# Two instructions of VectorE's per-tile program change places in a fused token-pooling, attention and mixture-of-experts kernel

## The chip, the cores and the metric

One core of one Trainium2 chip. The metric is the device time of one execution, in microseconds (us); lower is better. The kernel before took 865.73 us (median of three runs, 865.56 to 868.95).

## What is computed

The reference takes 64 sequences of 125 frames and 192 channels. It pools pairs of frames with a softmax over the two, which leaves 62 tokens for each sequence. Then comes attention with 12 heads whose scores are mixed across heads before the softmax and again behind it, and then a mixture of 16 experts with a shared branch. Both blocks have a layer norm ahead of them and a residual sum around them:

```python
h = _L0_tok_ref(x, w)                       # softmax pooling of frame pairs
h = h + _L0_attn_ref(_layernorm(h), ...)    # attn = softmax(mix(q k) + b_l); mix again; @ v; project
h = h + _L0_ffn_ref(_layernorm(h), ...)     # sigmoid gate, 496 tokens for each expert, plus shared branch
```

## The kernel before

Two sequences (124 tokens) make a tile; there are 32 tiles. The first stage, up to about 394 us, does everything as far as the second layer norm and the gate's scores. It is a software pipeline written out by hand: every engine runs `step(i, par)` for i from -3 to 34 (`pipeline` and the loops at L791, L1018 and L1534), and each step holds pieces of several tiles: the pooling and first layer norm of tile i+2, the queries, keys and values of tile i+1, the softmax of tile i, the output of attention of tile i-1, and the residual sum, second layer norm and gate of tile i-2. `live(i, off)` says whether tile i+off exists. Behind this stage come the search for each expert's tokens and the experts; the change does not touch them.

Each engine runs its instructions in the order in which they are written; between engines, and between dependent instructions of one engine, semaphores set the order. The steps' pieces that matter here, with their lines:

- TensorE (PE) makes the scores of tile i in two banks of 6 heads each. The first bank is complete with `other_scores` (L1360), the second with `main_scores(par, 1)` (L1349, second time). Late in each step it makes the gate's product of tile i-2 (L1512, recorded as L1330 `w_gate_sb`), which waits for `ks0_ready` (scaled keys, VectorE L904) among others; the first bank's scores of the next step follow behind it in its queue. It turns the row of the second layer norm (hn2) at L1451 and L1452, which wait for `hn2_ready`.
- VectorE (DVE) takes the negative maximum over the keys of each half of the heads (`greatest`, L918, writing `minus_max`), the residual sum `h_out` of tile i-2 (L944), its statistics (L947, then `variance`: L888, L890), a sum for the values (L959), the second half's difference of maximum and `b_l` (L967, `below`), the normalised row hn2 (L894 `row`, by `normalised`), and in `shifted` the bias (L926) and its addition to the second half's scores (L929). Behind the exponentials come their sums (L980), the reciprocal (L983), the probabilities (L986), the scaled keys of tile i+1 (L904), the pooling and first norm of tile i+2 (L997 to L890) and the scaled values (L380); the step ends with `hn` (L894 `hn`).
- GpSimd (POOL) makes the first half's bias from the first maximum (`first_bias`, L559 and L562), then the reciprocal root of the second norm's variance (`rstd2`, L572, waiting for L890's `var2_ready`), then the frame differences for TensorE (L582, `dT`) and for VectorE (L588, `diff`, which waits for a load), and the scaled keys and values (L550, L380).
- ScalarE (ACT) takes the first half's exponentials head by head (L708) as soon as POOL's bias is there, copies the turned hn2 (L731), and takes the second half's at once (L715), waiting for L929's `shift_ready`.

L894 `row` waits for `rstd2_ready`; L967 waits for the second maximum; L926 waits for L967.

Of the kernel before, what the change touches and what calls it, by code (L numbers as in the profile page):

```python
# [5 lines left out]
ALU = mybir.AluOpType  # L6
# [13 lines left out]
HEADS = 12  # L20
# [15 lines left out]
HALF = HEADS // 2  # L36
# [34 lines left out]
def count_ge(eng, sem, value):  # L71

    if isinstance(value, int) and value <= 0:
        return
    eng.wait_ge(sem, value)


def live(i, off):

    return not isinstance(i, int) or 0 <= i + off < TILES  # L80


def upto(t, off):

    if isinstance(t, int):
        return min(t + off + 1, TILES)
    return t + (off + 1)
# [15 lines left out]
def audio_tower(nc, xT, xp, w_tok, w_qkv, b_qkv, w_l, b_l, w_w, b_w, w_proj, b_proj,  # L103
# [4 lines left out]
    with ExitStack() as ctx:  # L108
        ctx.enter_context(nc.allow_non_contiguous_dma(reason="layout of small tables"))

        def sb(name, shape, dt=F32, scope=ctx):
            return scope.enter_context(nc.sbuf_tensor(name, shape, dt))

        def sem(name):
            return ctx.enter_context(nc.semaphore(name))
# [47 lines left out]
        bl_all = sb("bl_all", [SP_, HEADS], scope=att)  # L163
# [21 lines left out]
        below = [sb(f"below{b}", [SP_, HALF], scope=att) for b in range(2)]  # L185
        exp_bias = [sb(f"exp_bias{p}", [SP_, HEADS], scope=att) for p in range(2)]
        minus_max = [sb(f"minus_max{p}", [SP_, HEADS], scope=att) for p in range(2)]
# [95 lines left out]
        s_mm = sem("s_mm")  # L283
        max_ready = sem("max_ready")
        below0_ready = sem("below0_ready")
        below1_ready = sem("below1_ready")
# [8 lines left out]
        exp_done = sem("exp_done")  # L295
# [99 lines left out]
        def apart(eng):  # L395


            eng.sem_inc(own_waits[eng.engine], 1)
# [484 lines left out]
        def _(dve):  # L883
            def variance(stats, seq, n, var_ready):

                dve.wait_ge(seq, n)
                apart(dve)
                dve.bn_aggr(stats[:, 6:8], stats[:, 0:6]).then_inc(seq, 1)  # L888
                dve.wait_ge(seq, n + 1)
                dve.tensor_scalar(stats[:, 8:9], stats[:, 7:8], LN_EPS, None, ALU.add).then_inc(var_ready, 1)  # L890
# [25 lines left out]
            def greatest(p, b):  # L916

                dve.tensor_reduce(minus_max[p][:, HALF * b:HALF * (b + 1)],  # L918
                                  ps_s[b][0:SP_, 0:HALF * WIN].rearrange("p (g m) -> p g m", m=WIN),
                                  AX.X, ALU.max, negate=True).then_inc(max_ready, 1)  # L920

            def shifted(t, p):

                scores = ps_s[1][0:SP_, 0:HALF * WIN].rearrange("p (g m) -> p g m", m=WIN)
                dve.wait_ge(below1_ready, upto(t, 0))
                dve.tensor_tensor(exp_bias[p][:, HALF:HEADS], below[1][:], bl_all[:, HALF:HEADS],  # L926
                                  ALU.add).then_inc(bias1_ready, 1)
                dve.wait_ge(bias1_ready, upto(t, 0))
                dve.tensor_tensor(scores, scores, exp_bias[p][:, HALF:HEADS].unsqueeze(2)  # L929
                                  .to_broadcast([SP_, HALF, WIN]), ALU.add).then_inc(shift_ready, 1)  # L930

            def shared_act(n, b, p, f):
                dve.wait_ge(sh_silu, n + 1)
                dve.wait_ge(sh_u_mm, n + 1)

                dve.tensor_tensor(act_sh[p][:, f, :], silu[b][:], ps_u[b][:, 0:GT], ALU.mult).then_inc(sh_act, 1)

            def step(i, par):

                tr, m = i - 2, 3 * upto(i - 2, -1)  # L940
                h_out = h_all[:, bass.ds(tr, 1), :].rearrange("p a c -> p (a c)") if live(i, -2) else None
                if live(i, -2):
                    dve.wait_ge(r_mm, upto(tr, 0))
                    dve.tensor_tensor(h_out, h_out, ps_r, ALU.add).then_inc(res_seq, 1)  # L944
                    dve.wait_ge(res_seq, m + 1)
                    apart(dve)
                    dve.bn_stats(stats2[:, 0:6], h_out).then_inc(res_seq, 1)  # L947
                if live(i, 0):
                    t, p = i, par
                    dve.wait_ge(s_mm, 2 * upto(t, -1) + 1)  # L950
                    count_ge(dve, exp_done, upto(t, -2))
                    greatest(p, 0)
                if live(i, -2):
                    variance(stats2, res_seq, m + 2, var2_ready)
                if live(i, 1):

                    t, p = i + 1, (par + 1) % 2
                    dve.wait_ge(hnT_ready, upto(t, 0))
                    dve.tensor_reduce(hnT[p][0:HC, :, :, WIN], hnT[p][0:HC, :, :, 0:WIN], AX.X,  # L959
                                      ALU.add).then_inc(hsum_ready, 1)  # L960
                if i >= TILES and i < TILES + 2:
                    shared_act(i - TILES, i - TILES, 0, i - TILES)
                if live(i, 0):
                    dve.wait_ge(s_mm, 2 * upto(i, 0))
                    greatest(par, 1)
                    dve.wait_ge(max_ready, 2 * upto(i, 0))
                    dve.tensor_tensor(below[1][:], minus_max[par][:, HALF:HEADS], bl_all[:, HALF:HEADS],  # L967
                                      ALU.subtract).then_inc(below1_ready, 1)
                if live(i, -2):
                    count_ge(dve, hn2T_mm, upto(tr, -2))  # L970
                    if not (isinstance(tr, int) and tr < 2):
                        dve.wait_ge(row_stored[par], stored_of(tr, par, -2))
                    dve.wait_ge(rstd2_ready, upto(tr, 0))
                    normalised(row[par][:, 0:C], h_out, stats2, rstd2[par]).then_inc(hn2_ready, 1)
                if live(i, 0):
                    shifted(i, par)
                if live(i, 0):

                    dve.wait_ge(exp_done, upto(i, 0))
                    dve.tensor_reduce(ssum[par][:, HALF:HEADS], ps_s_both[:, 1], AX.X,  # L980
                                      ALU.add).then_inc(sum_ready, 1)
                    dve.wait_ge(sum_ready, upto(i, 0))
                    dve.reciprocal(ssum[par][:], ssum[par][:]).then_inc(recip_ready, 1)  # L983
                    dve.wait_ge(recip_ready, upto(i, 0))
                    count_ge(dve, pt_mm, upto(i, -2))
                    dve.tensor_tensor(prob[par][:, :, 0:WIN].rearrange("p (b g) m -> p b g m", b=2), ps_s_both,  # L986
                                      ssum[par][:].rearrange("p (b g) -> p b g", b=2).unsqueeze(3)
                                      .to_broadcast([SP_, 2, HALF, WIN]), ALU.mult).then_inc(prob_ready, 1)
                if live(i, 1):
                    scaled_keys(i + 1, (par + 1) % 2)  # L990

                tp, n = i + 2, 4 * upto(i + 2, -1)
                h_in = h_all[:, bass.ds(tp, 1), :].rearrange("p a c -> p (a c)") if live(i, 2) else None
                if live(i, 2):
                    dve.wait_ge(diff_ready, upto(tp, 0))
                    dve.wait_ge(pool_tanh, upto(tp, 0))
                    dve.scalar_tensor_tensor(out=ps_pool, in0=ps_pool, scalar=1.0, in1=diff[par][:],  # L997
                                             op0=ALU.add, op1=ALU.mult).then_inc(pool_seq, 1)
                    dve.wait_ge(pool_seq, n + 1)
                    dve.scalar_tensor_tensor(out=h_in, in0=ps_pool, scalar=0.5, in1=xp_in[par][:, 1, :],  # L1000
                                             op0=ALU.mult, op1=ALU.add).then_inc(pool_seq, 1)
                    dve.wait_ge(pool_seq, n + 2)
                    apart(dve)
                    dve.bn_stats(stats1[:, 0:6], h_in).then_inc(pool_seq, 1)  # L1004
                    variance(stats1, pool_seq, n + 3, var1_ready)
                if live(i, 1):
                    t, p = i + 1, (par + 1) % 2
                    dve.wait_ge(v1_ready, upto(t, 0))
                    if isinstance(t, int) and t == 0:
                        dve.wait_ge(mix_out_loaded, 16 * 3)  # L1010
                    count_ge(dve, o_mm, upto(t, -2))
                    scale_values(dve, p, 1, ps_v1).then_inc(vs1_ready, 1)
                if live(i, 2):
                    count_ge(dve, hnT_mm, upto(tp, -2))
                    dve.wait_ge(rstd1_ready, upto(tp, 0))
                    normalised(hn[par][:], h_in, stats1, rstd1[par]).then_inc(hn_ready, 1)
# [769 lines left out]
```

## Time and profile before

| | |
|---|---|
| median of three runs | 865.73 us (865.56 to 868.95) |
| the profiled execution's own time | 863.99 us |
| its span, first to last instruction | 861.9 us |
| busy: PE / DVE / ACT / POOL | 95% / 77% / 50% / 52% |
| instructions on DVE | 1437 |
| granted TensorE clock, mean | 0.994 |

Times in the rows below are from the span's start. A busy PE is a row of pipelined matmuls and no sign that PE sets the pace; which engine does is read from the chain of waits, stage by stage.

### The profile page before, as it was taken

What the parts mean: (1) busy time and instruction counts of PE and PEld (TensorE: products, weight loads), DVE (VectorE), ACT (ScalarE), POOL (GpSimd) and SP (SyncE); (2) the same over time, 40 slices, a digit from 0 to 9 for tenths busy, and PEclk for the clock granted to TensorE, in tenths of its full rate; (3) what the DMA queues carried; (4) which work ended last, traced back from release to release, by engine and by line L of the source; (5) the groups of instructions that cost most, each with busy time, mean ns of one, the idle gap of its engine ahead of it and who ended that gap; (6) DMA issues with size and microseconds to landing.
All of it is one profiled execution on the core that took longest, in us unless ns stands there. A gap on an engine that the chain in (4) does not pass through costs nothing.

```text
span 861.9 us, 16266 instructions
## 1 busy us (share of the span) xinstructions
PE 817.4 (95%) x4994; PEld 616.8 (72%) x4994; DVE 662.8 (77%) x1437; ACT 435.2 (50%) x1260; POOL 444.7 (52%) x453
## 2 busy tenths in 40 slices
PE   8999999999999999989999998999999999999993
PEld 6666666666666666645555767888888888888883
DVE  3888888888898888846877448887777888888852
ACT  2666666666666666631111144555555555555530
POOL 3556555555555556420000132777766777767754
PEclk9999999999999999999999999999999999999998
DMA  4711111111111111000010065666666666666432
GB/s 94 177 49 39 44 48 46 46 47 46 46 43 43 43 45 37 10 15 24 22 33 24 21 167 120 139 139 140 139 140 149 143 148 143 147 144 142 90 29 23
DMA packets 70926, 68.61 MB, mean 80 GB/s; under 512 B 34573, under 2 KB 58894, under 8 KB 70863
## 3 DMA queue, kind: packets, MB, share of 16 engines
q1 hardware_dynamic: 29490, 54.82, 23.1%
q0 software_dynamic: 40960, 12.99, 10.7%
q8 instruction: 32, 0.52, 0.3%
q14 instruction: 32, 0.25, 0.1%
q10 hardware_dynamic: 412, 0.02, 0.0%
HBM read 55.08 MB, written 12.44 MB: 78 GB/s over the span
## 4 chain that ended last, share of the span: by engine, by line
PE 51%; DVE 29%; issue 11%; ACT 4%; DMA 2%; POOL 1%; POOLq 0%; DVEq 0%; SPq 0%; ACTq 0%
PE bank L1330 28%; PE bank L1690 8%; DVE ks L904 5%; PE bank L1692 4%; PE bank L1374 3%; DVE vs L380 3%; DVE minus_max L918 2%; DVE ssum L980 2%; DVE prob L986 2%; ACT bank L715 2%; PE bank L1368 2%; PE bank L1644 2%; PE bank L1336 1%; DVE row L894 1%; DVE stats L1004 1%
## 5 line engine op out<-in xcount | busy, mean ns | idle before, releaser
L653 POOL DMA_INDIRECT out_h<-base,idx_s x64 | 141.8, 2216 | 78.1 <-DVE base L1253 47.0
L834 ACT ACTIVATE silu<-bank 128x496 f32<-128x496 f32 x96 | 56.3, 586 | 126.8 <-PE bank L1330 126.2
L1261 DVE TENSOR_TENSOR act_sh<-silu,bank 128x496 f32<-128x496 f32 x96 | 64.3, 670 | 59.2 <-PE bank L1330 50.4
L1690 PE MATMUL bank<-w_down,act_hi 128*124 128x384 f32 x360 | 103.1, 356 | 2.0 <-DVE base L1253 2.0
L1692 PE MATMUL bank<-w_down,act_lo 128*124 128x192 f32 x360 | 90.3, 251 | 0.0
L634 POOL DMA_INDIRECT xg<-rows_scratch,idx_g x56 | 73.9, 1320 | 29.4 <-issue 27.8
L1330 PE MATMUL bank<-x_hi,w_hi 128*128 128x496 f32 x192 | 75.6, 394 | 1.2 <-issue 1.2
L1330 PE MATMUL bank<-x_hi,w_lo 128*128 128x496 f32 x192 | 74.6, 389 | 0.0
L1330 PE MATMUL bank<-x_rem,w_hi 128*128 128x496 f32 x192 | 74.2, 387 | 0.0
L1330 PE MATMUL bank<-x_lo,w_hi 128*128 128x496 f32 x192 | 74.2, 386 | 0.0
L1330 PE MATMUL bank<-x_rem,w_lo 128*128 128x496 f32 x192 | 73.8, 384 | 0.0
L841 ACT CAST act_hi<-act_sh 128x496 fp32r<-128x496 f32 x96 | 57.7, 601 | 27.5 <-DVE act_sh L1261 27.5
L708 ACT ACTIVATE bank<-bank,exp_bias 126x62 f32<-126x62 f32 x192 | 55.2, 289 | 32.1 <-POOL exp_bias L562 32.0
L1483 PE MATMUL bank<-vs,probT 128*64 128x192 f32 (+1 forms) x768 | 69.4, 330 | 0.0
L380 POOL TENSOR_TENSOR vs<-v_sb,mix_out 128x1152 f32<-128x1152 f32 x32 | 68.9, 2153 | 0.0
L1690 PEld LDWEIGHTS bank<-w_down,act_hi 128*124 128x124 f32 x360 | 66.3, 184 | 2.8 <-DVE base L1253 2.3
L1692 PEld LDWEIGHTS bank<-w_down,act_lo 128*124 128x124 f32 x360 | 67.5, 187 | 0.5
L1268 DVE TENSOR_TENSOR act_lo<-act_sh,act_hi 128x496 fp32r<-128x496 f32 x96 | 64.6, 673 | 4.3 <-ACT act_hi L841 0.9
L618 POOL DMA_INDIRECT xg<-rows_scratch,idx_all x8 | 10.6, 1326 | 105.2 <-issue 105.2
L1195 DVE TENSOR_TENSOR w_lo<-raw_in,w_hi 128x768 fp32r<-128x768 f32 x64 | 60.7, 952 | 3.1 <-ACT w_hi L809 3.1
L1483 PEld LDWEIGHTS bank<-vs,probT 128*64 128x64 f32 (+1 forms) x768 | 51.1, 136 | 14.3 <-issue 7.2
L1330 PEld LDWEIGHTS bank<-hnT,w_qkv_sb 96*128 96x128 f32 (+1 forms) x384 | 45.3, 190 | 18.7 <-ACT hnT L722 18.7
(182 smaller groups left out, 1946.5 us busy)
## 6 DMA issues: line engine op xcount, KB each, us to landing
raw_in<-in_w_main SPq DMA_DIRECT2D x16, 768.0 KB, 5.6
raw_in<-in_w_rem SPq DMA_DIRECT2D x32, 384.0 KB, 7.2
raw_down<-in_wd SPq DMA_DIRECT2D x16, 576.0 KB, 5.0
xT_in<-in_xT SPq DMA_DIRECT2D x32, 186.0 KB, 2.4
xp_in<-in_xp SPq DMA_DIRECT2D x32, 186.0 KB
rows_scratch<-row SPq DMA_DIRECT2D x32, 100.8 KB
out_h<-base SPq DMA_DIRECT2D x8, 372.0 KB
out_h<-base,idx_s POOLq DMA_INDIRECT x64, 7.0
```

Of the source, the lines that this page charges most:

```text
L380: return eng.tensor_tensor(vs[p][:, s, 0:PAIRS, :].rearrange("p j (g d) -> p j g d", d=HD), values.rearrange("p (g d) -> p g d", d=HD).uns ...
L634: pool.indirect_dma_start(out=xg[p][:, j, :], out_offset=None, in_=rows_dram, in_offset=bass.IndirectOffsetOnAxis(ap=idx_g[p][:, j:j + 1]. ...
L653: pool.indirect_dma_start(out=out_rows, out_offset=bass.IndirectOffsetOnAxis(ap=idx_s[p][:, j:j + 1].bitcast(U32), axis=0), in_=yo[p][:, j ...
L834: nc.scalar.activation(silu[f % 2][:], ps_g[f % 2][:, 0:CAP], ACT.Silu).then_inc(silu_ready, 1)
L841: nc.scalar.copy(act_hi[p][:, f, :], act_full[f % 2]).then_inc(act_hi_ready, 1)
L1195: dve.tensor_tensor(w_lo[p][:, m, half, :], raw_in[:, m, half, :], w_hi[p][:, m, half, :].bitcast(F32), ALU.subtract).then_inc(w_lo_ready, 1)
L1261: dve.tensor_tensor(act_full[f % 2], silu[f % 2][:], ps_u[f % 2][:, 0:CAP], ALU.mult).then_inc(act_ready, 1)
L1268: dve.tensor_tensor(act_lo[p][:, f, :], act_full[f % 2], act_hi[p][:, f, :].bitcast(F32), ALU.subtract).then_inc(act_lo_ready, 1)
L1330: ins = nc.tensor.matmul(out, lhsT, rhs, start=(n == 0), stop=(n == len(pairs) - 1))
L1483: ins = nc.tensor.matmul(ps_o[at, :], probT[p][:, j, at], vs[p][:, s, j, :], start=(j == 0), stop=(j == PAIRS - 1))
L1690: nc.tensor.matmul(ps_y[j % 2][0:SLOTS, 0:2 * C], act_hi[p][:, f, slots], w_down[p][:, f].rearrange("p a c -> p (a c)"), start=(f == 0), s ...
L1692: ins = nc.tensor.matmul(ps_y[j % 2][0:SLOTS, C:2 * C], act_lo[p][:, f, slots], w_down[p][:, f, 0, :], start=False, stop=(f == FC_EXP - 1))
```

## The change

Two moves inside VectorE's `step`; no instruction is added, removed or resized, and no other engine's program changes. First, the first half's maximum, with its two waits, goes from behind the statistics' L947 to ahead of the residual sum L944. Second, the wait for the second maximum and the difference L967 go from ahead of the hn2 row (L894) to behind it.

```diff
+                if live(i, 0):
+                    t, p = i, par
+                    dve.wait_ge(s_mm, 2 * upto(t, -1) + 1)
+                    count_ge(dve, exp_done, upto(t, -2))
+                    greatest(p, 0)
                 if live(i, -2):
                     dve.wait_ge(r_mm, upto(tr, 0))
                     dve.tensor_tensor(h_out, h_out, ps_r, ALU.add).then_inc(res_seq, 1)
                     dve.wait_ge(res_seq, m + 1)
                     apart(dve)
                     dve.bn_stats(stats2[:, 0:6], h_out).then_inc(res_seq, 1)
-                if live(i, 0):
-                    t, p = i, par
-                    dve.wait_ge(s_mm, 2 * upto(t, -1) + 1)
-                    count_ge(dve, exp_done, upto(t, -2))
-                    greatest(p, 0)
                 if live(i, -2):
                     variance(stats2, res_seq, m + 2, var2_ready)
...
                     greatest(par, 1)
-                    dve.wait_ge(max_ready, 2 * upto(i, 0))
-                    dve.tensor_tensor(below[1][:], minus_max[par][:, HALF:HEADS], bl_all[:, HALF:HEADS],
-                                      ALU.subtract).then_inc(below1_ready, 1)
                 if live(i, -2):
...
                     normalised(row[par][:, 0:C], h_out, stats2, rstd2[par]).then_inc(hn2_ready, 1)
                 if live(i, 0):
+                    dve.wait_ge(max_ready, 2 * upto(i, 0))
+                    dve.tensor_tensor(below[1][:], minus_max[par][:, HALF:HEADS], bl_all[:, HALF:HEADS],
+                                      ALU.subtract).then_inc(below1_ready, 1)
                     shifted(i, par)
```

## Rows read from the trace of the kernel before

**Rows 1.** The page's chain that ended last, share of the span by engine.

```profile
PE 51%; DVE 29%; issue 11%; ACT 4%; DMA 2%; POOL 1%; POOLq 0%; DVEq 0%; SPq 0%; ACTq 0%
```

**Rows 2.** Timeline of DVE, one step: start, length, engine, line, operation, tiles, idle before.

```profile
192.12 0.55 DVE L980 TENSOR_REDUCE ssum<-bank 126x6 f32<-126x372 f32 x1 [0.63 <-ACT bank L715]
...
193.81 1.70 DVE L904 TENSOR_TENSOR ks<-bank,mix_in 128x1488 f32<-128x1488 f32 x1
...
198.69 0.35 DVE L944 TENSOR_TENSOR h_all<-h_all,bank 124x192 f32<-124x192 f32 x1
...
199.46 0.53 DVE L918 TENSOR_REDUCE minus_max<-bank 126x6 f32<-126x372 f32 x1
199.90 0.17 DVE L888 BATCH_NORM_AGGREGATE stats<-stats 124x2 f32<-124x6 f32 x1
...
201.06 0.69 DVE L967 TENSOR_TENSOR below<-minus_max,bl_all 126x6 f32<-126x6 f32 x1
201.67 0.37 DVE L894 TENSOR_SCALAR row<-h_all,stats,rstd 124x192 f32<-124x192 f32 x1
...
203.33 0.55 DVE L980 TENSOR_REDUCE ssum<-bank 126x6 f32<-126x372 f32 x1 [0.63 <-ACT bank L715]
```

**Rows 3.** Chain of waits in that step: start, length, what.

```profile
201.14 0.53 issue
```

**Rows 4.** Timeline of POOL, the same step.

```profile
200.51 0.55 POOL L572 TENSOR_TENSOR rstd<-stats,minus_half 124x1 f32<-124x1 f32 x1
201.02 0.70 POOL L582 TENSOR_TENSOR dT<-xT_in 96x248 f32<-96x248 f32 x1
202.80 0.60 POOL L588 TENSOR_TENSOR diff<-xp_in 124x192 f32<-124x192 f32 x1 [1.07 <-DMA xp_in<-in_xp]
```

**Rows 5.** Timeline of DVE in an early step, without L582 beside L967.

```profile
23.63 0.17 DVE L967 TENSOR_TENSOR below<-minus_max,bl_all 126x6 f32<-126x6 f32 x1
23.83 0.17 DVE L926 TENSOR_TENSOR exp_bias<-below,bl_all 126x6 f32<-126x6 f32 x1
...
25.15 0.55 DVE L980 TENSOR_REDUCE ssum<-bank 126x6 f32<-126x372 f32 x1 [0.56 <-ACT bank L715]
```

**Rows 6.** Timeline of DVE, steps 29 and 30, which have no L582.

```profile
349.34 0.55 DVE L980 TENSOR_REDUCE ssum<-bank 126x6 f32<-126x372 f32 x1 [0.95 <-ACT bank L715]
...
360.40 0.55 DVE L980 TENSOR_REDUCE ssum<-bank 126x6 f32<-126x372 f32 x1 [0.95 <-ACT bank L715]
```

**Rows 7.** Timeline of all engines, end of step 30 and step 31.

```profile
362.09 1.70 DVE L904 TENSOR_TENSOR ks<-bank,mix_in 128x1488 f32<-128x1488 f32 x1
...
364.05 0.67 PE L1330 MATMUL bank<-w_gate_sb,hn2T 128*124 128x16 f32 x4 [0.30 <-DVE ks L904]
...
367.19 0.55 DVE L918 TENSOR_REDUCE minus_max<-bank 126x6 f32<-126x372 f32 x1 [0.73 <-PE bank L1360]
...
368.77 2.15 POOL L380 TENSOR_TENSOR vs<-v_sb,mix_out 128x1152 f32<-128x1152 f32 x1
...
368.94 2.09 DVE L894 TENSOR_SCALAR row<-h_all,stats,rstd 124x192 f32<-124x192 f32 x1 [0.25 <-POOL rstd L572]
...
370.96 0.20 DVE L926 TENSOR_TENSOR exp_bias<-below,bl_all 126x6 f32<-126x6 f32 x1
...
372.33 0.55 DVE L980 TENSOR_REDUCE ssum<-bank 126x6 f32<-126x372 f32 x1 [0.59 <-ACT bank L715]
...
374.16 0.86 PE L1491 MATMUL bank<-ident,prob 126*128 126x126 f32 x6 [0.54 <-DVE prob L986]
```

**Rows 8.** Timeline of PE, the gate's product in the step of Rows 2.

```profile
195.76 0.67 PE L1330 MATMUL bank<-w_gate_sb,hn2T 128*124 128x16 f32 x4
```

**Rows 9.** Timeline of DVE and POOL, step 32: residual sum to rstd2, nothing between.

```profile
376.64 0.35 DVE L944 TENSOR_TENSOR h_all<-h_all,bank 124x192 f32<-124x192 f32 x1 [2.54 <-PE bank L1330]
...
377.86 0.15 DVE L890 TENSOR_SCALAR stats<-stats 124x1 f32<-124x1 f32 x1
...
378.10 0.55 POOL L572 TENSOR_TENSOR rstd<-stats,minus_half 124x1 f32<-124x1 f32 x1 [6.74 <-DVE stats L890]
```

## The prediction, on record before the run

> **What bounds the kernel now.** I read the page first: the chain that ended last gives PE 51% and DVE 29% of the span [rows 1], but that is a mean over stages, so the next view is the chain inside the stage that the change touches, up to about 394 us. There the chain runs down VectorE's own list in almost every piece of a step. So I read VectorE's timeline for one step: from one L980 to the next are 11.21 us (192.12 to 203.33), and VectorE stands idle in it once, 0.63 us ahead of L980, waiting for ScalarE's L715 [rows 2]. The step repeats with almost no variation: 26 steps (i = 3 to 28) look like this one.
>
> One piece of that step is odd. L967 handles 6 numbers in each partition, as L926 does, and yet stands for 0.69 us [rows 2], where it took 0.17 in an early step [rows 5]; the chain books 0.53 us of it as time in which nothing shown was waited for [rows 3]. POOL's timeline has the cause: L582 runs from 201.02 to 201.72 [rows 4], L967 starts 0.04 behind its start and ends at 201.75, 0.03 behind its end. In all 26 steps L967 is 0.68 to 0.69 long; in the six without L582 beside it, it is not. So L967, which reads two tensors in SBUF, is held while POOL's instruction runs, and everything behind it on VectorE is held too. Steps 29 and 30, without L582, are 11.06 long (349.34 to 360.40), with 0.95 idle ahead of L980 [rows 6]: there the first half's exponentials set the end, so being rid of the hold alone is worth 0.15 a step at most while the first maximum stays where it is.
>
> **The change, part by part.** Nothing is added, removed or resized, so only waits can move. I follow the new order from one L980 to the next.
>
> To the new place of the first maximum. VectorE reaches it where L944 stands now, 6.57 behind L980 (198.69 - 192.12) [rows 2]. But it needs the first bank's scores. In step 31 this wait shows: L904 starts at 362.09, PE's gate product at 364.05 is released by it, and L918 starts at 367.19, released by the scores [rows 7]. L904 to gate is 1.96 there, and 1.95 in the ordinary step (193.81 to 195.76) [rows 2, 8], so PE hangs on the scaled keys there too, and the scores come 5.10 behind L904's start (367.19 - 362.09). With 1.69 from L980 to L904 [rows 2] that makes 6.79: the first maximum waits 0.22 at its new place. In the present order the residual sum and L947 fill that time.
>
> From the first maximum to rstd2. The next instruction starts 0.44 behind a maximum (199.46 to 199.90) [rows 2]. Residual sum, bn_stats, aggregate, variance and POOL's reaction are then one dependent row with nothing between, as in step 32: L944 to L572 is 1.46 (376.64 to 378.10) [rows 9]. In the present order L918 filled the gap behind L947, so the statistics lose cover as well. L572 starts at 6.79 + 0.44 + 1.46 = 8.69 behind L980; now it is at 8.39 (200.51 - 192.12) [rows 2, 4].
>
> From rstd2 to the second exponential. The row of hn2 cannot start before L572 (0.55 long) has ended, but POOL starts L582 0.51 behind L572's start (200.51 to 201.02) [rows 4]. So L582 is always under way when the row may start. Step 31 shows what the row does then: it started 0.17 behind POOL's L380 and took 2.09 us, not 0.37, and the next instruction began 0.04 behind L380's end (370.92 to 370.96) [rows 2, 7]. So I take the row as held until L582 ends, 0.51 + 0.70 behind L572, and L967 0.04 later. L967 itself is then free, but L926 follows it by 0.20 (23.63 to 23.83), and L980 follows L926 by 1.32 (23.83 to 25.15) [rows 5]. The bounds for the hold: nothing, since behind L582 itself no row of the trace shows L894, and the full rest of L582, as behind L380; I take the full one, since that row is the same instruction. The Trainium skill (SBUF — State Buffer, section Who interferes with whom) says that a tensor_scalar may run in a two-port mode, and that it then shares a port pair with GpSimd which the one that starts first keeps for its whole instruction; by it the hold is full and a step is 11.46, without it 11.28, and the 2.09 above agrees with it.
>
> Sum for an ordinary step: 1.69 + 5.10 + 0.44 + 1.46 + 0.51 + 0.70 + 0.04 + 0.20 + 1.32 = 11.46, against 11.21: 0.25 more, and 6.5 us for 26 steps. The hold is not removed but handed from L967 to the row, and POOL's L572 with L582 behind it comes 0.30 later; L926 stands 0.24 behind L582's end in both orders.
>
> What is earlier and what it is worth: the first maximum moves from 7.34 to 6.79 behind L980, so POOL's first bias and ScalarE's six exponentials end some 0.55 earlier. In ordinary steps nothing is behind them, since L715 waits for L929 (shift) in the new order. The row ends about 0.11 behind L582 (371.03 against 370.92), so PE's turns and ScalarE's L731 come at most 0.1 from now's place relative to L980 and set nothing.
>
> Three steps without the hold (i = 2, 29, 30): 8.69 to L572, 0.55 and about 0.1 of reaction, 0.29 for the row (0.37 less 0.08 of overlap), 0.20 and 1.32 make 11.15 against 11.06: 0.3 in all, an estimate. Steps 0 and 1 have no tile i-2, and their order stays the same.
>
> Step 31. Now the residual sum and bn_stats run while VectorE waits for the scores, which come at 367.19; from there to L980 are 5.14 (372.33) [rows 7]. In the new order they come behind the maximum: 0.44 + 1.46 + 0.51 + 2.15 (L380) + 0.04 + 0.20 + 1.32 = 6.12. That is 1.0 more, and PE's L1491 waits for the probabilities behind it [rows 7], so the rest of the program starts that much later.
>
> Queues. No DMA is moved. Behind the first maximum's wait on VectorE stand the residual sum, its statistics and the second maximum; POOL's L572, and behind it L582, L588, L550 and L380, wait for those. L588 waits for its load 1.07 behind L582 [rows 4], so 0.30 less is still covered, and the keys and values behind L588 wait for ScalarE anyway.
>
> Sum: 6.5 + 0.3 + 1.0 = 7.8. The profiled execution took 863.99 (span 861.9 and 2.1 around it), so 871.8 by its own time. It lies 1.7 below the median of the runs, 865.73; against that the forecast is 873.5.
>
> **Rivals.**
> - Faster: neither cost is there. If PE's scores came by the time VectorE is ready (6.57) and the row ran free of L582, a step would be 6.57 + 0.44 + 1.46 + 0.55 + 0.1 + 0.29 + 0.20 + 1.32 = 10.93, and the earlier exponentials would keep up: -0.28 for 26 steps, -0.13 for three, +1.0 in step 31, -6.7: 859.0. For it speaks that steps 29 and 30 hang on the first exponentials [rows 6]; against it the two rows of step 31 [rows 7]. It decides if the scores come less than 4.88 behind L904 and the row is not held.
> - No change that can be told: only one of the two costs. Without the hold on the row L967 meets L582 instead, ends 0.03 behind it, L926 follows by some 0.03: 8.69 + 1.21 + 0.06 + 1.32 = 11.28, 3.1 us in all, 868.8. Without the wait for the scores: 11.24, some 1.4 in all, 867.1. For it speaks that both are seen in full in step 31 only, where POOL runs another instruction and PE another list.
> - Much slower: L588 (0.60) follows L582 so closely that it holds L967 or L926 too. That needs its load within 0.39 of L582's end, where L926 ends; 1.07 now less 0.30 is 0.77 [rows 4], so it can happen only where the load comes much earlier than in that step. If in all, some 0.5 more each: 886.5.
>
> **How the numbers follow.** The forecast (both costs) 0.71, one cost alone 0.20, neither 0.05, L588 as well 0.04. Half a percent, 4.3 us, is about what a measurement of this kernel can tell from no change: it begins at 870.1 above. Faster takes the 0.05 and 0.01 for what I did not see; the same the 0.20; slower the rest, 0.74. The range from 868.0 to 878.0 holds the forecast, the case without the hold and a few steps with L588; below and above it I leave some 0.1 each.
>
> **What would show it.** Right: steps of 11.4 to 11.5 between two L980; an idle of about 0.2 on VectorE ahead of the first L918, released by PE's L1360; L944 to L572 at 1.46; L894 row at 0.6 to 0.7 instead of 0.37, and about 2.1 in step 31; L967 at 0.17 everywhere; the second exponential still released by L929, with ScalarE idle between L708 and L731. In step 31, L980 at about 6.1 behind the first maximum. Wrong: rows of 0.37 beside L582, or no idle ahead of the first maximum; both together would make it faster. L967 still at 0.69 would mean that only the wait and the lost cover are paid.

## The result, and the profile after

The changed kernel takes 871.75 us (median of 8 runs, 870.74 to 874.08), the kernel before, beside it, 865.68 (8 runs, 863.74 to 868.95). The ratio is 1.0065, with a 95% interval of 1.0046 to 1.0084: slower by some 6 us. The profiled execution took 871.77 with a span of 869.8, 7.9 more than before's 861.9; the mean granted clock is 0.993.

I counted from one L980 to the next, as the prediction did. A timeline of VectorE in the kernel after, one of the ordinary steps; columns as in [rows 2].

```profile
195.25 0.55 DVE L980 TENSOR_REDUCE ssum<-bank 126x6 f32<-126x372 f32 x1 [0.53 <-ACT bank L715]
...
196.95 1.70 DVE L904 TENSOR_TENSOR ks<-bank,mix_in 128x1488 f32<-128x1488 f32 x1
...
201.54 0.37 DVE L894 TENSOR_SCALAR hn<-h_all,stats,rstd 124x192 f32<-124x192 f32 x1
202.05 0.55 DVE L918 TENSOR_REDUCE minus_max<-bank 126x6 f32<-126x372 f32 x1
202.51 0.34 DVE L949 TENSOR_TENSOR h_all<-h_all,bank 124x192 f32<-124x192 f32 x1
...
203.72 0.15 DVE L890 TENSOR_SCALAR stats<-stats 124x1 f32<-124x1 f32 x1
...
204.65 0.64 DVE L894 TENSOR_SCALAR row<-h_all,stats,rstd 124x192 f32<-124x192 f32 x1
205.21 0.15 DVE L974 TENSOR_TENSOR below<-minus_max,bl_all 126x6 f32<-126x6 f32 x1
205.40 0.17 DVE L926 TENSOR_TENSOR exp_bias<-below,bl_all 126x6 f32<-126x6 f32 x1
...
206.68 0.55 DVE L980 TENSOR_REDUCE ssum<-bank 126x6 f32<-126x372 f32 x1 [0.53 <-ACT bank L715]
```

From 195.25 to 206.68 are 11.43 us, against 11.21 [rows 2]. The first L918 stands where L944 stood, and there is a hole ahead of it: hn starts at 201.54, and what follows hn without a wait starts 0.29 behind it, at 201.83; L918 starts at 202.05. So 0.22 of waiting, and the scores are 5.10 behind L904's start (196.95 to 202.05), as in step 31 of before [rows 7]. Behind it residual sum, statistics and variance stand in a row. The row of hn2 is 0.64 long, and the difference with b_l, now L974, is 0.15 where L967 was 0.69.

POOL's timeline in the same step:

```profile
203.96 0.55 POOL L572 TENSOR_TENSOR rstd<-stats,minus_half 124x1 f32<-124x1 f32 x1 [0.80 <-DVE stats L890]
204.47 0.70 POOL L582 TENSOR_TENSOR dT<-xT_in 96x248 f32<-96x248 f32 x1
```

L572 now stands idle 0.80 for VectorE's variance and starts 8.71 behind L980 (203.96 - 195.25); it was 8.39 [rows 2, 4]. L582 ends at 205.17, and L974 starts 0.04 behind that: the row was held until then. In 25 of the 26 ordinary steps the row is 0.64 to 0.73 long. In step 9 it starts late, behind 0.36 us in which the trace shows nothing that it waited for, and is 0.38 long beside L582; so a hold of its full length is not seen there. The view of the tiles row and below (duration: least, median, most, in ns):

```profile
L894 DVE TENSOR_SCALAR row<-h_all,stats,rstd x32: 367/644/2090, 44.6 to 394.3; 124x192 f32<-124x192 f32 x32
L974 DVE TENSOR_TENSOR below<-minus_max,bl_all x32: 150/153/194, 23.6 to 377.5; 126x6 f32<-126x6 f32 x32
```

ScalarE's timeline, end of the step:

```profile
205.81 0.36 ACT L731 COPY hn2T<-bank 128x248 f32<-128x248 f32 x1 [0.69 <-PE bank L1452]
206.19 0.47 ACT L715 ACTIVATE bank<-bank 126x372 f32<-126x372 f32 x1
```

The first half's exponentials are done 0.69 before L731 may start, so the earlier first maximum left ScalarE idle and nothing more.

Step 31, timeline of VectorE and POOL:

```profile
372.92 0.55 DVE L918 TENSOR_REDUCE minus_max<-bank 126x6 f32<-126x372 f32 x1 [2.14 <-PE bank L1360]
...
375.34 2.15 POOL L380 TENSOR_TENSOR vs<-v_sb,mix_out 128x1152 f32<-128x1152 f32 x1
...
375.51 2.09 DVE L894 TENSOR_SCALAR row<-h_all,stats,rstd 124x192 f32<-124x192 f32 x1 [0.32 <-POOL rstd L572]
...
379.04 0.55 DVE L980 TENSOR_REDUCE ssum<-bank 126x6 f32<-126x372 f32 x1 [0.53 <-ACT bank L715]
```

The maximum comes as soon as the scores are there, and from it to L980 are 6.12 (379.04 - 372.92), where 5.14 were [rows 7].

The account, from the two traces: steps 3 to 28 together took 297.5 us against 291.9 (+5.6); steps 2, 29 and 30 +0.25; step 31 +0.98; the steps ahead of them -0.1. That is the 6.7 by which the last of these L980 is later (379.04 against 372.33). The rest of the span's 7.9, some 1.1, comes behind it, in code that the change doesn't touch: from that L980 to the span's end are 490.7 against 489.6. Over all nine profiled executions of this study that stretch is 489.5 to 494.1, without any order by what was changed (494.1 in e3, 489.5 in e4), so I don't count it to the change; what makes it vary is not shown.

One view misleads here. The page's chain of the kernel after names TensorE for most of the span, where before it was 51% [rows 1]:

```profile
PE 73%; DVE 16%; issue 3%; DMA 3%; POOL 2%; ACT 1%; POOLq 0%; SPq 0%; DVEq 0%
```

The chain of waits inside the step shows why (start, length, what):

```profile
193.92 0.33 PE bank L1451
...
198.94 1.49 PE bank L1330 x8
...
201.20 0.83 PE bank L1360 x8
...
202.05 0.55 DVE minus_max L918
...
202.90 0.02 DVEq L398
...
203.00 0.37 DVE stats L952
```

It goes back from L918 through PE's whole list without a gap, 8.1 us (193.92 to 202.05), to the row of hn2 of the step before. But the gate's product (L1330) starts 1.95 behind the start of L904, at 198.90, as it did in before (1.95 and 1.96, [rows 2, 7, 8]), and it keeps that distance in all nine traces (1.95 to 1.96 in the steps of the first stage, once 1.99, in e1), while its distance from L1451 goes from 4.88 in before to 4.98 in after. So PE's list has at least 0.1 to spare there, and the scaled keys set the scores. This chain, which runs through back-to-back matmuls, does not show that wait; e4 below tests the reading.

### The profile page after: what moved, and what is told of

Same layout as the page of the kernel before. It is cut to its first block, busy times and chain, and to the rows that moved or that the text cites. A ratio compares the mean times of both kernels' runs of the same rounds, so it can differ in the third digit from the quotient of the medians.

```text
span 869.8 us, 16266 instructions
## 1 busy us (share of the span) xinstructions
PE 819.8 (94%) x4994; PEld 616.3 (71%) x4994; DVE 663.6 (76%) x1437; ACT 437.9 (50%) x1260; POOL 446.9 (51%) x453
## 4 chain that ended last, share of the span: by engine, by line
PE 73%; DVE 16%; issue 3%; DMA 3%; POOL 2%; ACT 1%; POOLq 0%; SPq 0%; DVEq 0%
PE bank L1330 36%; PE bank L1690 8%; PE bank L1483 7%; PE bank L1692 4%; DVE minus_max L918 3%; PE bank L1374 3%; PE bank L1360 3%; PE bank L1491 3%; PE bank L1349 2%; DVE row L894 2%; PE bank L1368 2%; PE bank L1644 1%; PE bank L1336 1%; DVE stats L952 1%; DMA raw_in<-in_w_rem 1%
## 5 line engine op out<-in xcount | busy, mean ns | idle before, releaser
L1330 PE MATMUL bank<-x_hi,w_hi 128*128 128x496 f32 x192 | 75.8, 395 | 1.2 <-issue 1.2
L1330 PE MATMUL bank<-x_hi,w_lo 128*128 128x496 f32 x192 | 74.7, 389 | 0.0
L1330 PE MATMUL bank<-x_rem,w_hi 128*128 128x496 f32 x192 | 74.3, 387 | 0.0
L1330 PE MATMUL bank<-x_lo,w_hi 128*128 128x496 f32 x192 | 74.3, 387 | 0.0
L1330 PE MATMUL bank<-x_rem,w_lo 128*128 128x496 f32 x192 | 73.9, 385 | 0.0
L550 POOL TENSOR_TENSOR ks<-kT,mix_in 128x744 f32<-128x744 f32 x32 | 45.8, 1430 | 28.4 <-ACT kT L740 28.4
```

Of the source, the lines that this page charges most:

```text
L1330: ins = nc.tensor.matmul(out, lhsT, rhs, start=(n == 0), stop=(n == len(pairs) - 1))
```

## The experiments

All times are beside the kernel before on the same chip: 866.81 for e1 to e4, 866.17 for e5 to e7. Step means the time from one L980 (or what its line has become) to the next, for i = 3 to 28: the median of these 26. A few of them are longer, most by less than 0.8 us, one by 1.5.

**e1: the first move alone.** The kernel after, with the difference with b_l back ahead of the row:

```
                     greatest(par, 1)
+                    dve.wait_ge(max_ready, 2 * upto(i, 0))
+                    dve.tensor_tensor(below[1][:], ...)
...
                     normalised(row[par][:, 0:C], ...)
-                    dve.wait_ge(max_ready, 2 * upto(i, 0))
-                    dve.tensor_tensor(below[1][:], ...)
```

> The changed kernel with the second move undone: the first maximum stays ahead of the residual sum, L967 stands ahead of the row again. Theory (the first move makes VectorE wait for the scores and strips the statistics of their cover; the hold by POOL's L582 is only handed from L967 to the row): all of the loss stays, steps of 11.4 to 11.5 us between two L980, 6 to 9 us over before, L967 at 0.6 to 0.7 again and the row at 0.37. Rival (the second move costs, since the row now takes the hold that L967 had): steps of 11.2, the time of before.

Measured: 875.26 us, ratio 1.0107 (1.0087 to 1.0127); step 11.53. VectorE's timeline, end of a step:

```profile
193.94 0.52 DVE L967 TENSOR_TENSOR below<-minus_max,bl_all 126x6 f32<-126x6 f32 x1
194.38 0.37 DVE L894 TENSOR_SCALAR row<-h_all,stats,rstd 124x192 f32<-124x192 f32 x1
...
196.04 0.55 DVE L980 TENSOR_REDUCE ssum<-bank 126x6 f32<-126x372 f32 x1 [0.63 <-ACT bank L715]
```

L967 takes the hold again (0.52) and the row is 0.37. The first move alone costs 8.5 us, more than the whole change; steps 3 to 28 together are 7.9 longer (299.87 against 291.93).

**e2: the second move alone.** The kernel before, with the difference behind the row:

```
                     greatest(par, 1)
-                    dve.wait_ge(max_ready, 2 * upto(i, 0))
-                    dve.tensor_tensor(below[1][:], ...)
...
                 if live(i, 0):
+                    dve.wait_ge(max_ready, 2 * upto(i, 0))
+                    dve.tensor_tensor(below[1][:], ...)
                     shifted(i, par)
```

> The kernel before with the second move alone: the row ahead of L967, the first maximum in its old place. Theory: the hold changes its victim and L926 stands 0.24 behind the end of L582 in both orders, so steps stay at 11.21 and the time is that of before within 1 us; the row is 0.6 to 0.7 long and L967 0.17. Rival (the second move costs): steps of 11.4, some 6 us over before.

Measured: 862.84, ratio 0.9953 (0.9936 to 0.9970): a gain of 4.0, and the step is 11.12. VectorE's timeline, end of a step:

```profile
201.16 0.65 DVE L894 TENSOR_SCALAR row<-h_all,stats,rstd 124x192 f32<-124x192 f32 x1 [0.17 <-POOL rstd L572]
201.74 0.15 DVE L974 TENSOR_TENSOR below<-minus_max,bl_all 126x6 f32<-126x6 f32 x1
201.92 0.17 DVE L926 TENSOR_TENSOR exp_bias<-below,bl_all 126x6 f32<-126x6 f32 x1
...
203.21 0.55 DVE L980 TENSOR_REDUCE ssum<-bank 126x6 f32<-126x372 f32 x1 [0.53 <-ACT bank L715]
```

and ScalarE's, the same step:

```profile
202.35 0.39 ACT L731 COPY hn2T<-bank 128x248 f32<-128x248 f32 x1
202.71 0.47 ACT L715 ACTIVATE bank<-bank 126x372 f32<-126x372 f32 x1
```

The expectation missed: neither the time of before nor a loss came out, but a gain. The hold does change hands at no cost: 0.65 on the row, 0.15 on L974. The 0.09 come from what I had passed over. ScalarE's timeline of before:

```profile
202.56 0.37 ACT L731 COPY hn2T<-bank 128x248 f32<-128x248 f32 x1
202.83 0.47 ACT L715 ACTIVATE bank<-bank 126x372 f32<-126x372 f32 x1
```

In before the row started only behind the held L967, its turned copy L731 at 202.56 and L715, next on ScalarE, at 202.83, 0.13 behind the end of L929 (202.70), while L926 stood at 201.96: 1.37 from L926 to L980. With the row first the turned row comes before the shifted scores, L715 starts 0.04 behind the end of L929 (202.67), and L926 to L980 are 1.29 (201.92 to 203.21). The second move by itself is a gain. 26 steps with 0.09 less make 2.3 of the 4.0; the interval begins at 2.6, and no row shows where the rest lies.

**e3: the kernel after without POOL's instruction beside the row.** On POOL, L582 (dT, the frame difference for tile i+3) goes behind L588 from i = 2 on:

```
+                def frame_difference():
+                    ...   # the wait for xT and dT[p] = xT_in 0 - xT_in 1, as before
                 if live(i, 3):
+                    if i < 2:
+                        frame_difference()
                     ...
                     pool.tensor_tensor(diff[p][:], ...)
+                    if i >= 2:
+                        frame_difference()
```

> The changed kernel with POOL's frame difference for TensorE (L582) moved behind its second one (L588) in steps from 2 on, so that nothing of POOL runs beside the row and L967. Theory: the row falls to 0.37, a step to what the changed kernel's steps 29 and 30 show without L582, 11.16, so some 7 us under the changed kernel and, with 1 us lost in step 31, the time of before within 2 us. Rival (the row is long for another reason, such as its two scalar operands or the semaphore that it waits for): the row stays at 0.64 and a step at 11.43.

Measured: 866.79, ratio 1.0002 (0.9986 to 1.0018); step 11.16 to 11.17. VectorE's timeline (row L901, sums L987):

```profile
192.35 0.55 DVE L987 TENSOR_REDUCE ssum<-bank 126x6 f32<-126x372 f32 x1 [0.53 <-ACT bank L722]
...
201.75 0.38 DVE L901 TENSOR_SCALAR row<-h_all,stats,rstd 124x192 f32<-124x192 f32 x1
...
203.52 0.55 DVE L987 TENSOR_REDUCE ssum<-bank 126x6 f32<-126x372 f32 x1 [0.53 <-ACT bank L722]
```

The row is 0.38 with nothing beside it and the step falls by 0.26: in the new order the hold lies on the path in full. (The Trainium skill, SBUF — State Buffer, section Who interferes with whom, says that where a VectorE instruction uses the port pair shared with GpSimd, whichever of the two engines starts first keeps it for its whole instruction; these rows agree: 0.64 beside L582, 0.38 without. That the row runs in the two-port mode by which it would use the pair, no run here shows.)

**e4: the first maximum one place lower.** The kernel after with the residual sum ahead of the first maximum, and bn_stats still behind it:

```
+                if live(i, -2):
+                    dve.wait_ge(r_mm, upto(tr, 0))
+                    dve.tensor_tensor(h_out, h_out, ps_r, ALU.add).then_inc(res_seq, 1)
                 if live(i, 0):
                     ...
                     greatest(p, 0)
                 if live(i, -2):
-                    dve.wait_ge(r_mm, upto(tr, 0))
-                    dve.tensor_tensor(h_out, h_out, ps_r, ALU.add).then_inc(res_seq, 1)
                     dve.wait_ge(res_seq, m + 1)
```

> The changed kernel with the first maximum one place lower, between the residual sum and bn_stats; the row still ahead of L967, L582 as it was. Theory: VectorE reaches the maximum 6.85 behind L980, later than the scores (6.79), so the wait is gone, and the residual sum's result settles under the maximum; L582 then ends 9.46 behind L980 and a step is 10.97: 12 us under the changed kernel, 6 under before, with the row still held. Rival (PE's own list, released by the row, sets the step in the changed kernel, as its chain of waits suggests): the step stays at 11.2 or more, since the row is still held.

Measured: 859.34, ratio 0.9925 (0.9907 to 0.9944): faster than both; step 10.97. VectorE's timeline:

```profile
188.94 0.55 DVE L981 TENSOR_REDUCE ssum<-bank 126x6 f32<-126x372 f32 x1 [0.53 <-ACT bank L715]
...
195.51 0.35 DVE L944 TENSOR_TENSOR h_all<-h_all,bank 124x192 f32<-124x192 f32 x1
195.78 0.54 DVE L918 TENSOR_REDUCE minus_max<-bank 126x6 f32<-126x372 f32 x1
196.23 0.35 DVE L953 BATCH_NORM_STATS2 stats<-h_all 124x6 f32<-124x192 f32 x1
...
196.94 0.15 DVE L890 TENSOR_SCALAR stats<-stats 124x1 f32<-124x1 f32 x1
...
199.91 0.55 DVE L981 TENSOR_REDUCE ssum<-bank 126x6 f32<-126x372 f32 x1 [0.53 <-ACT bank L715]
```

The residual sum fills the time until the scores come, and the maximum fills the gap that bn_stats would wait for the sum. From L944's start to L890 are 1.43 (195.51 to 196.94); in after, from the same free place (201.83) to L890, 1.89. The 0.46 between them is the step's 0.46 (11.43 - 10.97), and splits into the 0.22 of waiting and 0.24 of lost cover. So both of the forecast's costs of the first move are real, and both belong to that one place in the order. The rival that PE's list, released by the row, sets the step is out: the step falls below 11.2 although the row is still held.

**e5: the kernel before without POOL's instruction beside L967.** The edit of e3, on before.

> The kernel before with L582 moved behind L588 in steps from 2 on, and nothing else. Theory: L967 falls from 0.69 to 0.17, and the step is then set by the first half's exponentials, as in steps 29 and 30 of the kernel before: 11.06, so 26 times 0.15, 4 us under before. Rival (the hold costs nothing, since VectorE had the idle 0.63 ahead of L980 to give): steps of 11.21, the time of before.

Measured: 863.16, ratio 0.9970 (0.9949 to 0.9991); step 11.06. VectorE's timeline:

```profile
199.20 0.17 DVE L974 TENSOR_TENSOR below<-minus_max,bl_all 126x6 f32<-126x6 f32 x1
...
201.32 0.55 DVE L987 TENSOR_REDUCE ssum<-bank 126x6 f32<-126x372 f32 x1 [0.95 <-ACT bank L722]
```

The difference (L974 here) is 0.17 without L582, and the step only 0.15 shorter, with 0.95 of idle ahead of L987: the picture of steps 29 and 30 [rows 6]. There L715, as L722 here, follows the first half's exponentials and the copy of hn2 on ScalarE without an idle time (here the copy starts at 200.53 and L722 at 200.77), so the exponentials set the end. The same edit that gave 0.26 in the new order therefore gives 0.15 in the old one.

**e6: e4 and the edit of e3 together.**

> The first maximum between the residual sum and bn_stats, the row ahead of L967, and L582 behind L588: no wait for scores, no lost cover, no hold. Theory: the row ends 9.3 behind L980 and L929 10.2, the first exponentials end at 9.95; the second one starts at 10.24 and a step is 10.74, 0.47 under before: 12 to 13 us less, about 854. Rival (PE's own list, released by the row, or the scaled keys set the step before that): steps of 10.9 to 11.0, no more than the 7 us that the lower maximum alone gave.

Measured: **853.21, ratio 0.9857 (0.9832 to 0.9882)**, the fastest of all; step 10.70. VectorE's timeline (row L901, sums L988):

```profile
185.55 0.55 DVE L988 TENSOR_REDUCE ssum<-bank 126x6 f32<-126x372 f32 x1 [0.53 <-ACT bank L722]
...
194.48 0.38 DVE L901 TENSOR_SCALAR row<-h_all,stats,rstd 124x192 f32<-124x192 f32 x1
...
196.25 0.55 DVE L988 TENSOR_REDUCE ssum<-bank 126x6 f32<-126x372 f32 x1 [0.53 <-ACT bank L722]
```

The step is 0.27 under that of e4, and the rival's 10.9 to 11.0 did not come: neither PE's list nor the scaled keys set the step before that.

**e7: the lower place of the first maximum alone.** The kernel before, with only bn_stats moved behind the first maximum:

```
                     dve.tensor_tensor(h_out, h_out, ps_r, ALU.add).then_inc(res_seq, 1)
-                    dve.wait_ge(res_seq, m + 1)
-                    apart(dve)
-                    dve.bn_stats(stats2[:, 0:6], h_out).then_inc(res_seq, 1)
                 if live(i, 0):
                     ...
                     greatest(p, 0)
+                if live(i, -2):
+                    dve.wait_ge(res_seq, m + 1)
+                    apart(dve)
+                    dve.bn_stats(stats2[:, 0:6], h_out).then_inc(res_seq, 1)
```

> The kernel before with the first maximum between the residual sum and bn_stats, L967 still ahead of the row, L582 as it was. Theory: the hold is L967's again, the row ends 0.2 later and the second exponential waits for the turned row as in the kernel before, so a step is 0.03 to 0.1 longer than the 10.97 with the row first: 11.0 to 11.07, 4 to 6 us under before. Rival (with the first maximum this early the order of row and L967 makes no difference): 10.97.

Measured: 861.57, ratio 0.9951 (0.9933 to 0.9969); step 11.06, so the second move is not idle in e4. VectorE's timeline:

```profile
198.67 0.53 DVE L968 TENSOR_TENSOR below<-minus_max,bl_all 126x6 f32<-126x6 f32 x1
...
200.78 0.55 DVE L981 TENSOR_REDUCE ssum<-bank 126x6 f32<-126x372 f32 x1 [0.63 <-ACT bank L715]
```

The steps of all kernels in one table (us):

| first maximum stands | difference first | row first | row first, L582 away |
|---|---|---|---|
| behind bn_stats (before) | 11.21; L582 away 11.06 (e5) | 11.12 (e2) | |
| between residual sum and bn_stats | 11.06 (e7) | 10.97 (e4) | 10.70 (e6) |
| ahead of the residual sum (after) | 11.53 (e1) | 11.43 (after) | 11.16 (e3) |

The parts add up: row first is worth 0.09 to 0.10 at each place of the maximum, the place after costs 0.31 to 0.32 against before and the place between gains 0.15, whichever of the two goes first behind it, and L582 away gives 0.26 to 0.27 once the row goes first.

The 0.15 that the place between gains comes from POOL. Timelines of VectorE and POOL in before, in the step of [rows 2], and of POOL in e4:

```profile
200.11 0.15 DVE L890 TENSOR_SCALAR stats<-stats 124x1 f32<-124x1 f32 x1
200.35 0.20 POOL L562 TENSOR_TENSOR exp_bias<-below,bl_all 126x6 f32<-126x6 f32 x1
```
```profile
197.18 0.55 POOL L572 TENSOR_TENSOR rstd<-stats,minus_half 124x1 f32<-124x1 f32 x1 [0.30 <-DVE stats L890]
```

L890 stands 7.99 behind L980 in before (200.11 - 192.12) and 8.00 in e4 (196.94 - 188.94). But in before POOL is still in the first half's bias (L562), and L572 follows it at 200.51 [rows 4], 0.40 behind L890. In e4 the bias is done before L890, POOL idles 0.30, and L572 starts 0.24 behind it (196.94 to 197.18), as in after (203.72 to 203.96). So both earlier places of the first maximum save 0.16 at POOL, and the place after pays 0.46 against the place between: 0.31 to 0.32 more than before.

## Why the prediction was right

**The wait at the new place** was read rightly, to the digit: 0.22, released by PE's scores 5.10 behind L904, from step 31 of before. The rival that PE's list would deliver earlier in ordinary steps falls.

**The lost cover** was read rightly: L949 to L572 is 1.45 (202.51 to 203.96; forecast 1.46), and e4 gives 0.24 back. The 0.30 by which L572 was to come later (0.32 measured) is not the two costs alone, though: 0.22 and 0.24 make 0.46, less the 0.16 for which L572 stood behind POOL's first bias in before. The forecast said of the earlier bias that in ordinary steps nothing is behind it; L572 was. The sum came out right because it took both places of L572 from rows, which hold this gain unnamed.

**The hold of the row** was read rightly: 0.64 in place of 0.37, L974 0.04 behind L582's end, 2.09 in step 31, and e3 and e6 without L582 have it at 0.38. The rival without a hold falls.

**Step 31** came out as forecast, 6.12 from the maximum to L980, and the three steps without L582 at +0.25 in all for 0.3.

**What was off is one size.** The step was to be 11.46 and is 11.43. The term is L926 to L980, taken as 1.32 from an early step and 1.28 here (205.40 to 206.68); the others are within 0.02 (L918 to L949 0.46 for 0.44, L949 to L572 1.45 for 1.46, L974 to L926 0.19 for 0.20, L980 to L904 1.70 for 1.69). Over 26 steps that is 0.9 of the 6.5 forecast. The 1.37 that L926 to L980 took in before held a wait of ScalarE for L731, which the row's earlier place removes; the sum had half of this gain in it, by the row it was taken from, but the text named no gain of the second move and said that L731 sets nothing. e2 shows 0.09 a step and 4.0 us. By the traces' steps 3 to 28 the first move costs 7.9 (e1) and the second gives 2.4 back (299.87 in e1 to 297.50), which leaves the 5.6 counted above.

**The total** was to be 7.8. The first stage gives 6.7, the medians some 6.1 (871.75 against the 873.5 that was forecast). That the profiled execution took 871.77 where the forecast by its own time was 871.8 is luck: the stage gave 1.1 less, and the code behind it, which the change leaves as it was, happened to take 1.1 more.

**The fourth rival** (L588 holds L926 too) was nowhere in the kernel after: L588 still waits 0.98 for its load behind L582. It was seen twice in the study: in step 3 of e2, where a late load had delayed the step and L588's data was there when L582 ended, and in step 9 of e3, where L588 goes first and the same VectorE instruction (L933 there) is 0.54. POOL's and VectorE's timelines in e2:

```profile
56.79 0.59 POOL L588 TENSOR_TENSOR diff<-xp_in 124x192 f32<-124x192 f32 x1
```
```profile
56.90 0.51 DVE L926 TENSOR_TENSOR exp_bias<-below,bl_all 126x6 f32<-126x6 f32 x1
```

L926 is 0.51 instead of 0.17 and ends 0.03 behind L588: the mechanism is there, its condition was not.

## What to carry to other kernels

When an instruction is moved up an in-order list, its inputs' arrival at the new place decides, not its own urgency: measure from the releasing instruction (here L904, 5.10 ahead) and leave independent work in front of it to fill the time, and put it into the gap of a dependent pair rather than ahead of the pair; one place further down turned a loss of 6 us into a gain of 7.5. Look at the lists of the other engines too: 0.15 of the 0.24 us a step by which e4 is under before come from an instruction of POOL that no longer stands behind another. Split a change of two moves, since one can pay for the other. An instruction that stands far above its usual length with the time booked to nothing may be held by another engine; find what runs beside it and move that one, because here reordering on the held engine only handed the hold to the next instruction of the kind.

## What the runs showed of the hardware

A hold on VectorE shows as a longer instruction, not as an idle time, and ends with POOL's instruction: L967 of 6 elements in each partition 0.52 to 0.69 for 0.17, the row 0.64 or 2.09 for 0.37. Its length is set by when the other engine ends and not by the work.

A dependent pair costs more than its lengths say, and here for two reasons. L949 to L952, which needs its result, is 0.49 from start to start (202.51 to 203.00) though L949 is 0.34 long. L952 starts 0.15 behind L949's end, and between them the program has a semaphore increment of its own (`apart`, L398, at 202.90 in the chain above). L974 to L926, a dependent pair without that increment, has 0.04 between end and start (205.36 to 205.40). The independent maximum in e4 starts 0.08 before the end of L944 (195.78 against 195.86), 0.27 behind its start. So some 0.2 a hop is what an independent instruction covers in this program. About half of it goes with the increment, an estimate from these pairs, since no run leaves the increment out. (The Trainium skill, VectorE: DVE Perf Modes, section The DRAIN you can't avoid, says of eight copies in a row that a semaphore behind each costs nothing extra; the short pairs here differ from that, 0.04 behind the end with a semaphore and no increment between them, 0.08 before it without.)
